# A feed-forward and expert kernel: GpSimd takes a share of the sigmoid stage, the list of units is built over five stages, and halves of a unit are sent one by one

## What was changed

In the sigmoid stage ScalarE no longer makes the unsigned integer. GpSimd takes the tanh, clips it from above and adds 257, so that the float's own rounding leaves the integer steps; VectorE's product subtracts 256 in the same instruction. For every third block GpSimd also subtracts 256 and multiplies by a float copy of the gate that ScalarE makes. Rings and counters follow (`gq` has four slots, `gated` becomes `gated_v` and `gated_p`). The maximum of a product is taken one block later. The first chunk of the first pass waits per half of the split input. In layer 1, `hidden_down` goes ahead of the router's places and row turns, and the list of units is built in stages 18, 19, 21, 22, 23 instead of 18 to 21. In the units the down product is ordered by half, each half has a PSUM bank, a counter and an indirect DMA released by itself; the destinations are computed before the products, and GpSimd reads its registers before it waits.

```diff
--- before.py
+++ after.py
@@ -41,7 +41,7 @@
...
 SECOND_AT = (2, 7, 11, 18)
-TABLE_AT = (18, 19, 20, 21)
+TABLE_AT = (18, 19, 21, 22, 23)
 BT = 8
@@ -191,8 +191,8 @@
...
         qb = [tmp_i[:, i * BLOCK:(i + 1) * BLOCK] for i in range(2)]
-        gq = [tmp_i[:, i * BLOCK:(i + 1) * BLOCK] for i in range(3)]
-        gs = [tmp_u[:, (4 + i) * BLOCK:(5 + i) * BLOCK] for i in range(2)]
+        gq = [tmp_i[:, i * BLOCK:(i + 1) * BLOCK] for i in range(4)]
+        gf = [tmp[:, (2 + i) * BLOCK:(3 + i) * BLOCK] for i in range(2)]
@@ -257,6 +257,12 @@
...
         prep_v = sem("prep_v")
+        u_half, u_down_a = sem("u_half"), sem("u_down_a")
+        gate_f, gate_u = sem('gate_f'), sem('gate_u')
+
+        def product_of(p):
+            return (gated_v, p - p // 3) if p % 3 else (gated_p, p // 3 + 1)
+
@@ -274,8 +280,8 @@
...
         gate_max = sem("gate_max")
-        gate_q, gate_t, gate_s, gated, gated_max = (
-            sem(s) for s in ("gate_q", "gate_t", "gate_s", "gated", "gated_max"))
+        gate_q, gate_t, gate_s, gated_v, gated_p, gated_max = (
+            sem(s) for s in ("gate_q", "gate_t", "gate_s", "gated_v", "gated_p", "gated_max"))
         up_q, gated_q, prod, prod_max = sem("up_q"), sem("gated_q"), sem("prod"), sem("prod_max")
@@ -448,7 +454,7 @@
...
             def refill(g, u):
-                sp.wait_ge(u_dst, RING * g + u - RING + 1)
+                sp.wait_ge(u_y, RING * g + u - RING + 1)
                 load(RING * g + u, u)
@@ -499,6 +505,20 @@
...
+            for p in range(BLOCKS):
+                at = big[:, p * BLOCK:(p + 1) * BLOCK]
+                pool.wait_ge(gate_t, p + 1)
+                shifted = pool.tensor_scalar(at, at, 1 - 2.0 ** -15, 257.0, ALU.min, ALU.add)
+                if p % 3:
+                    shifted.then_inc(gate_s, 1)
+                else:
+                    shifted.then_inc(gate_u, 1)
+                    pool.wait_ge(gate_u, 2 * (p // 3) + 1)
+                    pool.tensor_scalar(at, at, 256.0, None, ALU.subtract).then_inc(gate_u, 1)
+                    pool.wait_ge(gate_u, 2 * (p // 3) + 2)
+                    pool.wait_ge(gate_f, p // 3 + 1)
+                    pool.tensor_tensor(at, at, gf[p // 3 % 2], ALU.mult).then_inc(gated_p, 1)
+
@@ -538,14 +558,14 @@
...
                     i = RING * g + u
-                    pool.wait_ge(u_y, i + 1)
-                    pool.wait_ge(u_dst, i + 1)
                     first = pool.value_load(unit_i[0:1, 2, ds(i, 1)], min_val=0, max_val=UNITS)
...
                         pool.wait_ge(u_out[s], (first + (RING - 1 - s)) // RING * (16 * HALVES) + OUT0)
-                    pool.sem_inc(result_go, 1)
+                    pool.wait_ge(u_dst, i + 1)
                     for h in range(HALVES):
                         at = HALVES * u + h
+                        pool.wait_ge(u_y if h else u_half, i + 1)
+                        pool.sem_inc(result_go, 1)
                         pool.indirect_dma_start(out[:, :], bass.IndirectOffsetOnAxis(dst_i[:, at:at + 1], 0),
@@ -663,7 +683,7 @@
...
                 def chunk(cc, first):
-                    if chunk_ready is not None:
+                    if chunk_ready is not None and not first:
                         pe.wait_ge(chunk_ready, 2 * cc + 2)
@@ -672,6 +692,8 @@
...
                             o = ps[:, 2 * (it % 3) + half, :]
+                            if chunk_ready is not None and first and it == 0:
+                                pe.wait_ge(chunk_ready, half + 1)
                             r = [v[:, :, ds(16 * cc + 8 * half, 8), :] for v in (xh_v, xl_v)]
@@ -870,6 +892,8 @@
...
                     router(BATCH_AT.index(m))
+                if m >= LAG:
+                    hidden_down(m - LAG)
                 if m - 1 in BATCH_AT:
@@ -879,8 +903,6 @@
...
                     row_turn(2 * b + 1, 1)
-                if m >= LAG:
-                    hidden_down(m - LAG)
                 if t + 1 < T:
@@ -918,15 +940,15 @@
...
                 n = 0
-                for ht in range(HT):
-                    for hp, wp in ((0, 0), (0, 1), (1, 0)):
-                        for h in range(HALVES):
+                for h, done in enumerate((u_down_a, u_down)):
+                    for ht in range(HT):
+                        for hp, wp in ((0, 0), (0, 1), (1, 0)):
                             at = hp * H + ht * UROWS + h * P
-                            mm = pe.matmul(ps[:, 6 + u % 2, h * D:(h + 1) * D], h1r[u % 2][:, at:at + P],
+                            mm = pe.matmul(ps[:, 4 + 2 * (u % 2) + h, 0:D], h1r[u % 2][:, at:at + P],
                                            big16[:, ds(e * EXP + 2048 + wp * 1024 + ht * D, D)],
-                                           start=n == 0, stop=n >= 11 * HALVES, skip_group_check=True)
+                                           start=n % 12 == 0, stop=n % 12 == 11, skip_group_check=True)
                             n += 1
-                mm.then_inc(u_down, 1)
+                    mm.then_inc(done, 1)
@@ -1058,26 +1080,24 @@
...
             def gate_round(p):
-                act.activation(gq[p % 3], blk(p), ACT.Copy, scale=col(C_IG)).then_inc(gate_q, 1)
+                act.activation(gq[p % 4], blk(p), ACT.Copy, scale=col(C_IG)).then_inc(gate_q, 1)
...
                 act.wait_ge(gate_q, p + 1)
-                act.activation(blk(p), gq[p % 3], ACT.Tanh, scale=col(C_SGH)).then_inc(gate_t, 1)
-
-            def gate_sigma(p):
-                act.wait_ge(gate_t, p + 1)
-                act.activation(gs[p % 2], blk(p), ACT.Copy, bias=32768.0, scale=32768.0).then_inc(gate_s, 1)
-
-            gate_round(0)
-            gate_tanh(0)
+                act.activation(blk(p), gq[p % 4], ACT.Tanh, scale=col(C_SGH)).then_inc(gate_t, 1)
+
             for p in range(BLOCKS):
-                if p >= 2:
-                    act.wait_ge(gated, p - 1)
+                if p == 0:
+                    gate_round(0)
                 if p + 1 < BLOCKS:
+                    if p >= 3:
+                        act.wait_ge(*product_of(p - 3))
                     gate_round(p + 1)
-                gate_sigma(p)
-                if p + 1 < BLOCKS:
-                    gate_tanh(p + 1)
+                gate_tanh(p)
+                if p % 3 == 0:
+                    if p >= 6:
+                        act.wait_ge(gated_p, p // 3 - 1)
+                    act.activation(gf[p // 3 % 2], gq[p % 4], ACT.Copy).then_inc(gate_f, 1)
@@ -1443,27 +1463,32 @@
...
             mstep(dve.tensor_scalar(col(C_SGH), col(C_SG), 0.5, None, ALU.mult))
-            mstep(dve.tensor_scalar(col(C_SG16), col(C_SG), 1 / 65536.0, None, ALU.mult))
+            mstep(dve.tensor_scalar(col(C_SG16), col(C_SG), 0.5, None, ALU.mult))
             assert n_step == 9
...
             def gated_product(p):
-                dve.wait_ge(gate_s, p + 1)
-                dve.tensor_tensor(blk(p), gq[p % 3], gs[p % 2], ALU.mult).then_inc(gated, 1)
+                dve.wait_ge(gate_s, p - p // 3)
+                dve.scalar_tensor_tensor(out=blk(p), in0=blk(p), scalar=256.0, in1=gq[p % 4],
+                                         op0=ALU.subtract, op1=ALU.mult).then_inc(gated_v, 1)
...
             def gated_top(p):
-                dve.wait_ge(gated, p + 1)
+                dve.wait_ge(*product_of(p))
                 abs_max(maxes[:, 3, p:p + 1], blk(p)).then_inc(gated_max, 1)
...
             for p in range(BLOCKS):
-                gated_product(p)
+                if p % 3:
+                    gated_product(p)
                 if p + UP_LEAD < BLOCKS:
                     up_max(p + UP_LEAD)
-                gated_top(p)
+                if p:
+                    gated_top(p - 1)
+                if p == BLOCKS - 1:
+                    gated_top(p)
                 if p + UP_LEAD == BLOCKS - 1:
@@ -1699,16 +1724,19 @@
...
+
+            def table_which():
+
...
+
+            def table_units():
+
...
-
-            def table_units():
-
@@ -1744,6 +1772,8 @@
...
                 if m == TABLE_AT[3]:
+                    table_which()
+                if m == TABLE_AT[4]:
                     table_units()
@@ -1765,17 +1795,16 @@
...
                 e = dve.value_load(unit_i[0:1, 0, ds(i, 1)], min_val=0, max_val=E)
-                dve.wait_ge(u_down, i + 1)
                 dve.wait_ge(u_load[u], 16 * g + 16)
...
                     dve.wait_ge(u_out[u], 16 * HALVES * g + OUT0)
-                for h in range(HALVES):
-                    ins = dve.tensor_scalar(yr[u][:, h * D:(h + 1) * D], ps[:, 6 + u % 2, h * D:(h + 1) * D],
-                                            tail32[:, u, h, ds(e, 1)], None, ALU.mult)
-                ins.then_inc(u_y, 1)
                 dve.tensor_tensor(dst_i[:, HALVES * u:HALVES * (u + 1)],
...
                                   consts[:, K_TRASH + HALVES * u:K_TRASH + HALVES * (u + 1)], ALU.min).then_inc(u_dst, 1)
+                for h, done, made in ((0, u_down_a, u_half), (1, u_down, u_y)):
```

(3 more changed lines are left out.)

## The computation

```python
# layer 0: LSTM over 64 steps, then a quantised feed-forward block
up   = act_qdq(x @ lpbq_dequant(w_up).T)
gate = act_qdq(x @ lpbq_dequant(w_gate).T)
sig  = fixed_qdq_u16(sigmoid(gate))      # clip(round(65536*s), 0, 65535) / 65536
gate = act_qdq(gate * sig)               # act_qdq: scale = max|x| / 32767, round, clip
o    = act_qdq(gate * up)
x    = x + o @ lpbq_dequant(w_down).T
# layer 1: tanh RNN over 64 steps, then a mixture of experts
shared = gelu(flat @ sw1 + sb1) @ sw2 + sb2
h1     = gelu(einsum('td,edh->teh', flat, rw1) + rb1)
mixed  = sum over the top 2 of 8 experts of weight * (h1 @ rw2 + rb2)
x      = x + shared + mixed
```

## The kernel as it stood

| What | Before |
|---|---|
| Time, median of three | 934.16 us |
| The profiled execution: its time / its span | 932.63 us / 930.9 us |
| Granted TensorE clock, mean | 0.973 |
| PE / DVE / ACT / POOL busy, share of span | 90% / 67% / 54% / 23% |
| Window 310 to 378 us (sigmoid stage, 68 us): PE, DVE, ACT, POOL busy | 58.31, 68.00, 63.73, 0.00 us |
| Window 680 to 708 us (end of the shared stage, 28 us): the same | 26.13, 9.22, 10.12, 18.30 us |
| Window 760 to 840 us (units, 80 us): the same | 79.41, 48.10, 25.13, 54.65 us |

### Profiler output for the unedited kernel

The page is one execution under the profiler, slowest core; times in us unless marked ns, Lnnn a source line. Parts: engine busy times, 40 slices in busy tenths (PEclk is TensorE's granted clock), DMA queues, the critical chain, the costliest instruction groups (busy, mean ns, idle before and its releaser), DMA issues.

```text
span 930.9 us, 28085 instructions
## 1 busy us (share of the span) xinstructions
PE 836.9 (90%) x10526; PEld 638.9 (69%) x10527; DVE 624.3 (67%) x1389; ACT 498.1 (54%) x985; POOL 214.9 (23%) x179
## 2 busy tenths in 40 slices
PE   6999999995999988599689998999898999999993
PEld 5888888884444433244378886776566888888883
DVE  5677777787645999799866646566834656656562
ACT  4566666655444999588655536566532233233330
POOL 1000000000000000000000002755571456866665
PEclk9999999998999999799799999999999999999998
DMA  7416101020000000000024446346327857877773
GB/s 179 101 24 135 44 19 23 19 42 13 1 0 1 1 0 0 0 1 0 1 48 124 113 128 175 108 117 198 115 81 173 107 83 107 121 103 103 98 98 46
DMA packets 122065, 66.32 MB, mean 71 GB/s; under 512 B 90866, under 2 KB 115845, under 8 KB 121991
## 3 DMA queue, kind: packets, MB, share of 16 engines
q1 hardware_dynamic: 106094, 42.01, 22.1%
q0 software_dynamic: 15856, 23.27, 13.2%
q10 hardware_dynamic: 40, 0.01, 0.0%
HBM read 19.20 MB, written 28.27 MB: 51 GB/s over the span
## 4 chain that ended last, share of the span: by engine, by line
PE 54%; DVE 24%; issue 7%; ACT 7%; DMA 3%; POOL 2%; POOLq 1%; SPq 1%; ACTq 0%; DVEq 0%
PE ps L679 12%; PE ps L908 7%; PE ps L925 7%; PE ps L602 7%; DVE maxes L1434 6%; PE ps L705 5%; PE ps L799 4%; PE ps L785 3%; DVE big L1454 3%; PE ps L721 3%; PE ps L741 2%; POOL out L549 2%; ACT big L981 2%; DVE big L1311 2%; DVE cstate L1308 2%
## 5 line engine op out<-in xcount | busy, mean ns | idle before, releaser
L549 POOL DMA_INDIRECT out<-tmp,wt_l x78 | 125.1, 1604 | 96.3 <-issue 65.0
L1207 ACT ACTIVATE tmp<-ps,b_t 128x256 f32<-128x256 f32 x156 | 65.4, 470 | 145.3 <-PE ps L908 145.3
L503 POOL MEMSET wt_l<- 128x532 f16 x1 | 0.5, 541 | 554.1 <-PE ps L705 554.1
L679 PE MATMUL ps<-xh,wt_h 128*128 (+1 forms) x288 | 111.9, 388 | 16.5 <-DVE maxes L1434 9.5
L602 PE MATMUL ps<-big 128*128 128x64 f16 x3072 | 102.1, 194 | 16.1 <-DVE big L1316 15.1
L602 PEld LDWEIGHTS ps<-big 128*128 128x128 f16 x3072 | 95.2, 98 | 25.6 <-DVE big L1316 24.3
L908 PE MATMUL ps<-big 128*128 128x256 f16 x936 | 108.8, 273 | 3.9 <-issue 3.3
L679 PE MATMUL ps<-xh,wt_l 128*128 (+1 forms) x288 | 111.5, 387 | 0.0
L679 PE MATMUL ps<-xl,wt_h 128*128 (+1 forms) x288 | 111.3, 386 | 0.0
L1434 DVE TENSOR_REDUCE maxes<-big (+1 forms) x72 | 87.3, 1215 | 32.2 <-ACT big L1056 28.7
L925 PE MATMUL ps<-big 128*128 x936 | 108.4, 273 | 0.0
(11 more groups left out here) (249 smaller groups left out, 1606.6 us busy)
## 6 DMA issues: line engine op xcount, KB each, us to landing
tmp<-in_L_ffn_rw SPq DMA_DIRECT2D x16, 512.0 KB, 4.1
out<-xn SPq DMA_DIRECT2D x16, 256.0 KB, 4.0
rows<-wt_l POOLq DMA_DIRECT2D x1, 1862.0 KB, 10.0
xn<-in_x SPq DMA_DIRECT2D x2, 768.0 KB, 7.7
out<-tmp,wt_l POOLq DMA_INDIRECT x78
big<-in_L_cond_Wx SPq DMA_DIRECT2D x1, 1024.0 KB, 6.1
big<-in_L_cond_Wh SPq DMA_DIRECT2D x1, 1024.0 KB, 8.7
xn<-in_x SPq DMA_DIRECT2D x2, 512.0 KB, 5.8
```

Source lines behind the costliest of these rows:

```text
L549: pool.indirect_dma_start(out[:, :], bass.IndirectOffsetOnAxis(dst_i[:, at:at + 1], 0), yr[u][:, h * D:(h + 1) * D], None, bounds_check=T ...
L679: mm = pe.matmul(o, w[:, piece, k * P:(k + 1) * P], r[x][:, k, :, :], start=n == 0, stop=n == 5)
L1207: ins = act.activation(hfr[u % 2][:, ht * UROWS:(ht + 1) * UROWS], ps[:, 2 * (u % 2) + b, (ht % 2) * UROWS:(ht % 2 + 1) * UROWS], ACT.Gelu ...
```

## A guess before measuring

VectorE was taken to bound the sigmoid stage; removing every third product saves 9.0 us, 7.5 after waits. With 1 (first chunk), 2 (shared stage) and 1.8 (end), 12.3 us: 934.2 becomes about 922 us, between 915 and 931.

## Timing with the edit

The edit cost 7.1% of the run time.

The changed kernel takes 1001.06 us (median of four, 999.15 to 1001.99) beside 934.0 us for the kernel before (median of four, 932.59 to 935.69): ratio 1.0706, 95% interval 1.068 to 1.0731. It is 67 us slower, where 12 us less was forecast.

A forecast was written before the change was run, and what follows sets the result against it.

The forecast's parts named there:

- The bound before: Sigmoid stage: VectorE is the bound, three passes per block of 1024 columns, 3.39 us a block, no idle time.
- The price of GpSimd's passes: Sigmoid stage: one-input pass 1.04 us, two-input at most about twice that, together 6.3 us per three blocks, under 9.04.
- The slower rival: Sigmoid stage: if GpSimd's cost goes by bytes, five passes take 12.5 us per three blocks; about 948 us; chance 0.07.
- The half-chunk start: First chunk: starting after half of its split is worth about 1 us (six matmuls).
- The shared stage: Moving hidden_down ahead and spreading the table removes most of TensorE's 3.3 and 4.8 us waits; counted as 2 us.
- The limit that was named: Shared stage: GpSimd writes rows until 700 us; units begin at 708.6 us only after those are written and loaded.
- The units: Units: paced by TensorE at 5.24 us, which no part of the change alters.
- The end: End of last unit: its first half leaves one indirect issue of 1.6 us earlier; worth 1.8 us.

## Review

### Why the prediction was wrong

**The main cause of the 67 us** is the price of GpSimd's elementwise passes in the sigmoid stage. Per three blocks GpSimd got three passes of clip and add (3.63 to 4.66 us each on 128 x 1024 float32), one subtraction (2.78) and one product (2.34), 18.48 us with gaps, in a stage where the slowest engine had needed 10.17 us. Eight such groups give 66.5 us; 67 were measured. Three variants that differ from the changed kernel only in the sigmoid stage follow the same sum. Each measured value includes the 2.2 us that the other parts win, and the second and third are single runs (the kernel before alone spread over 4 us), so agreement to 1 us is partly luck:

| GpSimd in the sigmoid stage | Its time per three blocks | 8 x (that - 10.17) | Measured against before |
|---|---|---|---|
| as changed | 18.48 us | 66.5 us | +67.1 us |
| clips and adds only, all products on VectorE | 14.1 us (mean) | 31.4 us | +32.1 us |
| as changed, but adds without the clip | 13.51 us | 26.7 us | +26.8 us |
| not used, all other parts of the change kept | none | none, VectorE sets 10.17 | -2.2 us |

**The bound before: right.** The prediction said that VectorE, with three passes a block, set 3.39 us a block. It did. Afterwards it was busy only 31.17 us in a window of 68 where it had been busy all 68.00, mostly because it now waited for GpSimd; the eight products taken off it are 9 us in the whole stage.

**The price of GpSimd's passes: the step that failed.** The forecast scaled a memset of 532 elements in 0.54 us to 1.04 us for a one-input pass and about twice that for a two-input one, 6.3 us per three blocks. The two-input product at 2.34 us was near its 2.1. The one-input passes, taken at 1.04, measured 2.78 with one operation and 3.63 with two, in the kernel and also when measured alone behind the last unit, with every other engine idle. Scaling by elements failed even for the memset itself, which took 1.52 us over 128 x 1024 float32 in that measurement, and a memset gave no bound on a pass that reads and computes. The Trainium skill's GPSIMD Engine Reference, section Engine selection, says of one-input elementwise work that it is roughly line-rate on GpSimd; the measured passes contradict that here: 2.78 us against the 1.13 us steps of VectorE's passes over as many elements. The same table's factor of about two for two-input work agrees (2.34 us).

**The slower rival, 948 us by bytes instead of elements: right that GpSimd becomes the bound, wrong in its price rule.** It had GpSimd at 12.5 us per three blocks and got a chance of 0.07; 18.48 was the truth. By bytes a one-input pass would be 2.1 us and a two-input one 4.2; they took 2.78 and 2.34. It priced a clip and add like any other one-input pass, though the second operation alone cost 0.86 us (3.63 against 2.77).

**Overlap with VectorE: not in the forecast.** Clip passes beside a product of VectorE took 4.66 us instead of 3.63, by the count of 15 such passes about 15 us of the 67. The Trainium skill's GPSIMD Engine Reference, section Specifications, says that GpSimd shares its interfaces to SBUF, the on-chip memory that holds these tiles, with VectorE and contends with VectorE instructions that have two inputs there. The trace agrees: in the measurement of the passes alone, maxima (one input) beside them changed nothing (3.63 us), two-input products made 3.63 into 4.48 us. No run took the products away; that they cause the 4.66 rests on this and on the count. Without any contention GpSimd would still need about 16.4 us per three blocks (an estimate, 18.48 less two times 1.03), so this is a surcharge and not the cause.

**The half-chunk start, 1 us forecast.** It was worth nothing; this term of the sum failed too. The first matmul of that pass came 2.55 us after the first rounding of the input instead of 3.57, so 1.0 us earlier as forecast. But TensorE then filled its banks of PSUM (the memory that its results go to) and had to wait for ScalarE to empty the first (before, then after; total us, times, longest):

```profile
PE ps L679 <- ACT big L1056: 0.3, 1, 0.3
...
PE ps L701 <- ACT big L1078: 2.7, 1, 2.7
```

ScalarE began that 13.4 us after the first rounding in both kernels, once VectorE had finished its preparations, so the time won was waited away. From the first rounding of the input to the sigmoid stage it was 74.0 us before, and 74.0 again in four variants that kept the early start: without the sigmoid part, with adds but no clip, with maxima over 64 of 1024 columns, and with GpSimd waiting for each clip pass. In the changed kernel and in the variant with all products on VectorE it was 75.7 us: just behind the wait, from 240 to 250 us, part of the time went by at the lower clock level of 1.2 GHz (granted clock 0.83 of the upper level of 2.4 GHz in both, 1.00 before).

**The shared stage, 2 us forecast.** TensorE's wait for the chosen experts fell from 3.3 to 0.5 us, but that for the additions only from 4.8 to 4.3, so spreading the list removed little of it. The limit that was named held: TensorE was done with the shared stage 4.1 us earlier, counted from the last maximum of the sigmoid stage, but the units began only 2.9 us earlier, as the wait ahead of the first unit, now for the rows' loads, grew from 2.2 to 3.3 us.

**The units: said to be unchanged, 2.8 us longer.** From its first up product to its first down product TensorE needed 6.93 us instead of 6.15, one wait of 0.94 us came in, and its short idle stretches grew from 0.4 to 1.7 us. With the sigmoid part undone the units took as long (210.7 us), so a loss there belongs to the other parts. Its size varies, though: the same code for the units took 208.5 to 209.4 us in the four variants that changed only the sigmoid stage, against 208.0 before. Shared stage and units together came to 531.8 us before and to 0.0 to 3.3 us less in the six kernels with the change's other parts, where 2 us were forecast.

**The end, 1.8 us forecast, 1.8 measured.** From the last matmul to the end it is 12.5 us instead of 14.3: right. Together the parts outside the sigmoid stage won 2.2 us where 4.8 were forecast; the interval, 0.8 to 5.0, still holds the forecast, so it is the traces that show the half-chunk start to be worth nothing.

### What to carry to other kernels

Before work is moved to an idle engine, price the very instruction (operation, number of operations in it, number of inputs, type) on that engine from a run; a memset is no stand-in, and on GpSimd a second operation in a one-input pass is not free (0.86 us here). Then compare the sum per period of the new engine with the period of today's bound: the engine was idle, but it had room for only 10.17 us of work per three blocks and got 18.48. Beside two-input VectorE work expect a surcharge on one of the two engines. And before a start is moved forward, look for the next thing that the engine will wait for: here the bank that ScalarE empties came no earlier, and 1.0 us won at the start was gone by the sigmoid stage.

### What the runs showed of the hardware that was not expected

- A one-input GpSimd pass over 128 x 1024 float32 takes longer than a two-input one: subtraction 2.78 us, product 2.34 us, both with all else idle.
- A clip pass with one VectorE product of 1.23 us beside it was 1.03 us longer, and the product was not. Beside products back to back it was 0.85 us longer, and every third of those products took 1.95 us instead of 1.24. A pass that only adds stayed at 2.77 us in the kernel, and the product that began with it took 2.05 us; the one that began midway through a pass took 1.21, and neither paid. Which side pays depends on how they meet; no run showed by what rule.
- TensorE was idle 3.34 us before the units instead of 2.21, and the granted clock over the first 40 us of the units was 0.96 of the upper level of 2.4 GHz, where it had been 1.00. The wait alone does not settle it: with 3.3 to 3.6 us idle in all six kernels, the clock stayed at 1.00 in two (maxima over 64 of 1024 columns; all products on VectorE) and was 0.93 to 0.96 in four. TensorE's first products in the changed kernel:

```profile
776.43 7.09 PE ps L930 x48
783.52 2.62 PE ps L947 x24
```

The window's row (the window, its length, busy us of PE, PEld, DVE, ACT and POOL, granted TensorE clock, DMA share, GB/s):

```profile
776.00:816.00 40.00, 39.35 (x344) 34.38 (x345) 22.72 (x48) 13.05 (x32) 9.39 (x6) 0.96 0.77 129
```
